# A four-layer transformer kernel: closing stage with weights loaded earlier, the last chunk kept in SBUF, and roots by Newton steps on DVE

### What does this kernel compute?

```python
# end of L1: r = expert output + input, per batch
y = (r - mu) * rsqrt(var + 1e-12) * gamma[expert] + beta[expert]
# L2
basis = gram_schmidt(U) @ gram_schmidt(V).T
pooled = y.mean(axis=1)                       # over all 2048 rows of a batch
h1 = relu(pooled @ gate_w1.T + gate_b1)
strength = sigmoid(h1 @ gate_w2.T + gate_b2) * sigmoid(safety_score)
feats = (y @ basis) @ basis.T[:, :32]
y2 = y + strength * (feats @ resp_w.T + resp_b + safety_bias)
# L3
hidden = gelu(y2 @ down_W.T + down_b)
hidden = hidden @ expert_W[domain].T + expert_b[domain] + domain_emb[domain]
z = hidden @ up_W.T + up_b + y2
out = (z - mean(z)) * rsqrt(var(z) + 1e-5) * ln_gamma + ln_beta
```

### Which lines change?

Weights loaded in the experts' stage, the last chunk kept, Newton roots.

The small weights move out of `finish` into a class `Small`, whose 18 and more loads are issued on SP's queue during the second expert chunk, into buffers that earlier stages used for other things (`late`, `spare`, `work`). The last expert chunk is neither normalised, stored nor summed in `ffn`; it stays in SBUF (`last_x`), and `finish` normalises it on DVE between the folding steps, while PE sums its tiles by matmuls with ones. The transposed weights are all moved out of PSUM by ACT instead of partly by DVE, and the order of the folding is new: the mean, the gate and `strength` come last. In the chunk loop the reciprocal root, before a square root on ACT and a reciprocal on DVE one chunk later, becomes a bit-trick guess and three Newton steps on DVE, in the same chunk, followed at once by the scaling. The last chunk is written in two halves. The biases of `row` are added after the chain of folds.

```diff
 # ffn, SP, in the loop over chunks n
+                    if n == n_first + 1:
+                        for to, what in last_loads:
+                            sp.dma_start(to, what).then_inc(late_in, 16)
+                    if n == n_all - 1:
+                        continue
...
-                sp.wait_ge(y_out.sem, y_out.at(n_all - 1))
+                sp.wait_ge(y_out.sem, y_out.at(n_all - 2))
+                sp.wait_ge(late_in, 16 * len(last_loads))
 # ffn, POOL
-                for n in range(n_first, n_all):
+                for n in range(n_first, n_all - 1):
 # ffn, DVE, behind the loop
-                y = x[(n_all - 1) % 2][:]
-                stats(y)
-                variance(1e-12)
-                normalise(n_all - 1, y, y).then_inc(normal.sem, 1)
-                dve.wait_ge(rows_in, 32 * (len(starts) - 1))
-                dve.drain()
-                scale(y)
-                dve.drain()
-                shift(y).then_inc(y_last, 1)
 # finish, SP
-                for dst, src in mats:
-                    sp.dma_start(dst, src).then_inc(mats_in, 16)
-                sp.dma_start(x[:, 0], x_v[0]).then_inc(x_in[0], 16)
...
+                for n in range(n_chunks - 1):
+                    sp.dma_start(x[n], x_v[n]).then_inc(x_in[n], 16)
+                for n in range(n_chunks - 1):
                     sp.wait_ge(y_ready.sem, y_ready.at(n))
-                    sp.dma_start(y_v[n], x[:, n]).then_inc(y_out, 16)
+                    sp.dma_start(y_v[n], x[n]).then_inc(y_out, 16)
+                for j in range(2):
+                    sp.wait_ge(y_half.sem, y_half.at(j))
+                    sp.dma_start(y_v[n_chunks - 1][:, 2 * j:2 * j + 2], last_x[:, 2 * j:2 * j + 2]).then_inc(y_out, 16)
 # finish, ACT
-                def root(n):
-                    act.wait_ge(var_ready.sem, var_ready.at(n))
-                    act.activation(sd[:, n % 2], var[:, n % 2], ACT.Sqrt).then_inc(sd_ready.sem, 1)
 # finish, DVE, new functions
+                def statistics(n, eps):
+                    for t in range(TPC):
+                        dve.bn_stats(st[:, t, :], x[n][:, t, :])
+                    dve.drain()
+                    for t in range(TPC):
+                        dve.bn_aggr(mv[:, t, :], st[:, t, :])
+                    dve.drain()
+                    dve.tensor_scalar(var[:], mv[:, :, 1], eps, None, ALU.add)
+                    dve.drain()
+                    dve.tensor_scalar(bits[:], var[:].bitcast(I32), 1, None, ALU.arith_shift_right)
+                    dve.drain()
+                    dve.tensor_scalar(bits[:], bits[:], -1.0, RSQRT_MAGIC, ALU.mult, ALU.add)
+                    dve.drain()
+                    guess = bits[:].bitcast(F32)
+                    for i in range(3):
+                        dve.tensor_tensor(rstd[:], guess, guess, ALU.mult)
+                        dve.drain()
+                        dve.scalar_tensor_tensor(out=rstd[:], in0=rstd[:], scalar=-0.5, in1=var[:], op0=ALU.mult, op1=ALU.mult)
+                        dve.drain()
+                        dve.scalar_tensor_tensor(out=guess if i < 2 else rstd[:], in0=rstd[:], scalar=1.5, in1=guess, op0=ALU.add, op1=ALU.mult)
+                        dve.drain()
+                def affine(t, g, b):
+                    v = last_x[:, t, :]
+                    dve.scalar_tensor_tensor(out=v, in0=v, scalar=mv[:, t, 0:1], in1=g[:], op0=ALU.subtract, op1=ALU.mult)
                     dve.drain()
+                    return dve.scalar_tensor_tensor(out=v, in0=v, scalar=rstd[:, t:t + 1], in1=b[:], op0=ALU.mult, op1=ALU.add)
 # finish, DVE, the last expert chunk beside the folding
+                statistics(n_chunks - 1, 1e-12)
+                affine(0, e_gain, e_beta).then_inc(last_tile.sem, 1)
+                dve.wait_ge(basis_done, 1)
+                dve.tensor_copy(b32T[:].rearrange("p c r -> p (c r)"), ps[:, 0, 0:KT * R]).then_inc(basis_ready, 1)
+                affine(1, e_gain, e_beta).then_inc(last_tile.sem, 1)
...
+                dve.wait_ge(rows_in, 16 * len(rows))
+                dve.tensor_tensor(resp_row[:], resp_row[:], bias2[:], ALU.add)
+                dve.wait_ge(sums_done, 1)
...
+                hidden_weights(0)
+                hidden_weights(1)
+                dve.wait_ge(rows_folded, 1)
+                response(0)
+                response(1).then_inc(batch_ready, 1)
 # finish, DVE, the loop over chunks and the end
                 for n in range(n_chunks):
                     gather(n)
-                    if n >= 1:
-                        normalise(n - 1)
-                normalise(n_chunks - 1)
+                    statistics(n, 1e-5)
+                    if n < n_chunks - 1:
+                        for t in range(TPC):
+                            last = dve.tensor_scalar(x[n][:, t, :], x[n][:, t, :], mv[:, t, 0:1], rstd[:, t:t + 1],
+                                                     ALU.subtract, ALU.mult)
+                        last.then_inc(scaled.sem, 1)
+                for j in range(2):
+                    affine(2 * j, gain, beta)
+                    affine(2 * j + 1, gain, beta).then_inc(y_half.sem, 1)
```

More of the change, by code:

```diff
@@ L796, in _, with out_proj @@
                         move(n - 1, 1)
-def out_proj(nc, d, s, ident, wo, sums, w1, w2, ahead, batches, seq, dim, heads, dff):
+def out_proj(nc, d, s, ident, wo, sums, w1, w2, ahead, late, spare, work, totals, batches, seq, dim, heads, dff):
     KT = dim // P
@@ L811, in out_proj @@
     LEAD = 3
+    assert ROWS == TPC + len(totals)
     HALVES = 2
@@ L1000, in _ @@
                     dve.wait_ge(out_done.sem, out_done.at(u))
-                    dve.tensor_tensor(x[:, u % ROWS], out[:, u % OUT, :], x[:, u % ROWS], ALU.add).then_inc(x1_ready.sem, 1)
+                    dve.tensor_tensor(x[u % ROWS], out[:, u % OUT, :], x[u % ROWS], ALU.add).then_inc(x1_ready.sem, 1)
                     if u == LN_AT:
@@ L1455, in finish @@
     n_chunks = batches * NCB
-    TR = TPC * R
-    assert TR == P
+    assert TPC * R == P and batches == 2
     x_v = s["x3"].rearrange("(n t p) c -> n p t c", p=P, t=TPC)
@@ L1460, in finish @@
     NDOM = d["L3_cond_expert_W"].shape[0]
+    gw1, down_w, up_w, resp_w = small.gw1, small.down_w, small.up_w, small.resp_w
+    cols, gb1, gb2, gw2, down_b = small.cols, small.gb1, small.gb2, small.gw2, small.down_b
+    exp_w, exp_b = small.exp_w, small.exp_b
+    SUM, GATED, GATE = 0, 64, 96
+    RSQRT_MAGIC = float(0x5F3759DF)
     with Kit(nc) as k:
-        x = k.sb("x_f", [P, n_chunks, TPC, dim])
+        x_f = k.sb("x_f", [P, n_chunks - 1, TPC, dim])
+        x = [x_f[:, n] for n in range(n_chunks - 1)] + [last_x[:]]
         xT = k.sb("xT_f", [P, KT, CH])
@@ L1599, in turn @@
                 def turn(n, t):
-                    if t == 0:
+                    if t == 0 and n < n_chunks - 1:
                         pe.wait_ge(x_in[n], 16)
@@ L1637, in rise, with total @@
                           .then_inc(sum_done.sem, 1)
+                def total(col, chunk):
+                    return pe.matmul(ps[:, 3, SUM + col:SUM + col + 1], chunk, ones[:, 0:1], start=True, stop=True)
+                for c in range(KT):
+                    last = pe.transpose(ps[:, 0, c * P:(c + 1) * P], up_w[:, c, :], ident[:])
+                last.then_inc(mat_turned.sem, 1)
+                for m in range(2):
+                    for c in range(KT):
+                        last = pe.transpose(ps[0:R, 4 + m, c * P:(c + 1) * P], X[:, m, :, c], ident[:])
+                    last.then_inc(mat_turned.sem, 1)
@@ new lines, in _ @@
+                for bank, mat in ((1, gw1), (2, down_w)):
+                    for c in range(KT):
+                        last = pe.transpose(ps[:, bank, c * P:(c + 1) * P], mat[:, c * P:(c + 1) * P], ident[:])
+                    last.then_inc(mat_turned.sem, 1)
+                for c in range(KT):
+                    last = pe.transpose(ps[:, 3, c * P:(c + 1) * P], resp_w[:, c].rearrange("p t r -> p (t r)"), ident[:])
+                last.then_inc(mat_turned.sem, 1)
+                pe.wait_ge(mat_moved.sem, mat_moved.at(0))
@@ new lines, in _ @@
+                pe.wait_ge(experts_ready, 1)
+                for b in range(batches):
+                    last = pe.matmul(ps[:, 6 + b, :], expert[:, b, :], upT[:], start=True, stop=True)
+                last.then_inc(out_folded, 1)
+                pe.wait_ge(mat_moved.sem, mat_moved.at(2))
+                for c in range(KT):
+                    last = pe.matmul(ps[:, 0, c * R:(c + 1) * R], uT[:, 1, c * P:(c + 1) * P], uT[:, 0, 0:R], start=True, stop=True)
+                last.then_inc(basis_done, 1)
@@ new lines, in _ @@
+                for b in range(batches):
+                    last = pe.matmul(ps[:, 4 + b, :], expert_wide[:, b, :], upT[:], start=True, stop=True)
+                last.then_inc(rows_folded, 1)
+                pe.wait_ge(mat_moved.sem, mat_moved.at(4))
+                for c in range(KT):
```

(207 more changed lines are left out.)

226 lines of the change are left out of this document (71 added, 155 removed).

### What did one profiled run look like?

The page is one execution under the profiler, slowest core; times in us unless marked ns, Lnnn a source line. Parts: engine busy times, 40 slices in busy tenths (PEclk is TensorE's granted clock), DMA queues, the critical chain, the costliest instruction groups (busy, mean ns, idle before and its releaser), DMA issues. The chain is left out here.

```text
span 4213.8 us, 88830 instructions
## 1 busy us (share of the span) xinstructions
PE 4026.4 (96%) x35668; PEld 3260.8 (77%) x35732; DVE 2813.4 (67%) x3675; ACT 2381.1 (57%) x3410; POOL 2376.4 (56%) x987
## 2 busy tenths in 40 slices
PE   6996999999999999999999988999999999999967
PEld 4885888888888788878888766888888888888843
DVE  5664888888888888888888764434344344554436
ACT  3554888888888788888888742223323211311113
POOL 1114999999999899999999602222222011121106
PEclk9998999999999999999999999999999999999978
DMA  5888999999999899998998672001001200210032
GB/s 204 296 287 303 336 343 324 348 333 334 340 333 344 303 332 334 338 337 312 326 336 324 220 252 69 20 21 41 20 21 50 78 21 21 100 38 30 11 114 80
DMA packets 296593, 871.70 MB, mean 207 GB/s; under 512 B 37732, under 2 KB 120676, under 8 KB 227748
## 3 DMA queue, kind: packets, MB, share of 16 engines
q1 hardware_dynamic: 283236, 845.74, 57.0%
q10 hardware_dynamic: 11952, 19.93, 1.4%
q0 software_dynamic: 1168, 3.02, 0.2%
HBM read 759.54 MB, written 109.05 MB: 206 GB/s over the span
## 5 line engine op out<-in xcount | busy, mean ns | idle before, releaser
L640 POOL TENSOR_TENSOR scores<-scores,mask 128x2048 f32<-128x2048 f32 (+1 forms) x512 | 1961.0, 3875 | 125.9 <-DMA scores<-in_fside_Bx16xSxS 125.5
L741 DVE CUSTOM_DVE_ANT_0 scores<-ps_s,scores 128x2048 f32<-128x2048 f32 x512 | 1173.3, 2292 | 243.6 <-PE ps_s L655 145.7
L665 PE MATMUL ps_t<-ident,scores 128*128 128x128 f32 x8192 | 1095.5, 277 | 0.7 <-DVE probsT L748 0.7
L665 PEld LDWEIGHTS ps_t<-ident,scores 128*128 128x128 f32 x8192 | 921.9, 141 | 168.4 <-ACT probsT L775 62.5
L767 ACT ACTIVATE scores<-scores,neg_top 128x2048 f32<-128x2048 f32 x512 | 1027.0, 2006 | 37.3 <-DVE neg_top L741 27.8
L1263 ACT ACTIVATE act_out<-up,b 128x512 f32<-128x512 f32 x256 | 176.0, 688 | 976.8 <-PE up L127 976.6
L655 PE MATMUL ps_s<-keys,queries 96*128 96x512 f32 x2048 | 624.5, 425 | 48.6 <-DVE neg_top L741 18.4
L748 DVE COPY probsT<-ps_t 128x512 f32<-128x512 f32 x1024 | 660.5, 686 | 7.2 <-PE ps_t L665 7.1
L775 ACT ACTIVATE probsT<-ps_t 128x512 f32<-128x512 f32 x1024 | 551.9, 589 | 33.0 <-PE ps_t L665 21.2
L700 PE MATMUL ps_pv<-probsT,values 128*32 128x128 f32 x16384 | 556.0, 276 | 1.1 <-DVE probsT L748 0.9
L700 PEld LDWEIGHTS ps_pv<-probsT,values 128*32 128x32 f32 x16384 | 418.6, 109 | 87.7 <-issue 87.3
(11 more groups left out here) (311 smaller groups left out, 5086.1 us busy)
## 6 DMA issues: line engine op xcount, KB each, us to landing
scores<-in_fside_Bx16xSxS SPq DMA_DIRECT2D x512, 1024.0 KB, 7.3
mask<-scratch_mask SPq DMA_DIRECT2D x128, 512.0 KB, 7.9
queries<-scratch_q SPq DMA_DIRECT2D x384, 64.0 KB, 3.4
keys<-scratch_k SPq DMA_DIRECT2D x96, 256.0 KB, 7.3
scratch_q<-parts SPq DMA_DIRECT2D x64, 256.0 KB, 4.5
scratch_k<-parts SPq DMA_DIRECT2D x64, 256.0 KB, 3.0
scratch_mask<-mask_rows SPq DMA_DIRECT2D x32, 512.0 KB, 5.0
xin<-in_x SPq DMA_DIRECT2D x8, 1024.0 KB, 7.1
```

What stands on the lines that cost most here:

```text
L640: pool.tensor_tensor(part, part, mask[:, it % 2, 0:pool_cols(n)], ALU.add).then_inc(masked.sem, 1)
L665: last = pe.transpose(ps_t[:, bank, i * P:(i + 1) * P], scores[:, slot, kt * P:(kt + 1) * P], ident[:])
L741: dve.tensor_tensor_reduce(out=part, in0=ps_s[:], in1=part, scale=-1.0, scalar=-LOW, op0=ALU.add, op1=ALU.min, accum_out=neg_top[:, n % HG ...
```

### How long did it take before?

| what | value |
| --- | --- |
| median of 3 runs | 4214.85 us (4208.83 to 4218.61) |
| profiled execution, own time | 4215.78 us |
| its span | 4213.8 us |
| PE busy | 4026.4 us, 96% |
| DVE busy | 2813.4 us, 67% |
| ACT busy | 2381.1 us, 57% |
| POOL busy | 2376.4 us, 56% |
| mean granted PE clock | 0.979 |

### Did it help?

About level: a run takes 0.4% less time than it did.

| what | before | after |
| --- | --- | --- |
| median of 6 runs | 4214.01 us (4208.83 to 4218.61) | 4196.62 us (4193.89 to 4198.99) |
| ratio to before, 95% interval | | 0.996 (0.9948 to 0.9972) |
| profiled execution, own time and span | 4215.78, 4213.8 us | 4198.99, 4197.2 us |

What follows compares the result with a forecast made beforehand. The prediction took the prologue and the loop over eight chunks to bound the kernel. Its terms summed as 4214.85 - 34 (prologue) + 14 (loop) - 5 (end) = 4190 us, range 4178 to 4203.

Steps and rivals of the forecast that it cites:

- the prologue: Last expert sum to first hidden product: DVE's chain alone remains, 25 us instead of 59, so the loop starts 34 us earlier.
- the loop: Eight-chunk loop: DVE's small operations stand still while POOL works; period 14.2 us instead of 11.85, six giving back some 14 us.
- The end: Last chunk: 11.29 us block becomes a wait for POOL, Newton, 6 us of affine, a smaller store; nearly 5 us less.
- The feared slower case: Chunk loop: DVE's whole 8.6 + 3 us alternates with POOL's 9.2 us, period 21 us, 4231 us; chance of slower 0.02.

### Why was the prediction right about the outcome and wrong about the prologue?

The main cause of the measured outcome: the small weights come earlier and the last expert chunk stays in SBUF, which shortens the way from the last expert addition to the first hidden product from 58.9 to 33.1 us. Newton steps on DVE then take 15 us back in the loop over the chunks. The time went from 4214.01 to 4196.62 us. Two rows of the kernel before show what fell away, the closing stage's first operation on DVE and its first transpose of a weight on PE:

```profile
4050.52 0.17 DVE L1799 MEMSET ones_f<- 128x128 f32 x1 [7.11 <-PEq L119]
...
4067.21 0.47 PE L1650 MATMUL ps_f<-ident,gw 128*128 128x128 f32 x1 [11.17 <-DMA resp_w_in<-in_L_cond_resp_w]
```

The stage began 17.8 us after the last expert addition, and the first transpose came 16.7 us later, behind the loads. After the change the stage begins 1.0 us after the addition, and PE's first transpose comes at once, at 4034.09. From the first transpose to the first hidden product it became longer, 32.2 instead of 24.4 us; the kept chunk is now normalised and summed there. So by these marks, an estimate, the kept chunk gives some 9 us net and the early loads 17.

- **The prologue was mis-sized, and this is the step that failed.** The prediction counted DVE's chain alone for the way to the first hidden product and put 25 us, 34 less than before; it took 33.1 us, 25.8 less. DVE waits for PE four times there in the changed kernel:

```profile
4047.62 0.21 DVE L1812 COPY mid<-ps_f 32x64 f32<-32x64 f32 x1 [0.81 <-PE ps_f L1647]
...
4053.52 0.28 DVE L1815 COPY mid_down<-ps_f 32x128 f32<-32x128 f32 x1 [4.20 <-PE ps_f L1660]
...
4059.11 0.18 DVE L1823 TENSOR_REDUCE pooled<-ps_f 128x4 f32<-128x20 f32 x1 [2.12 <-PE ps_f L1602]
...
4061.57 0.22 DVE L1829 TENSOR_SCALAR h<-ps_f,gb 128x2 f32<-128x2 f32 x1 [1.96 <-PE ps_f L1671]
```

Without these 9.1 us it would be 24.0 us, an estimate from these rows: DVE's own part was about right, and the term for PE was missing. What sets the length is PE's queue, which works without a pause from the first fold (4037.87) to the last column sum (4059.11), the second half of it at a granted clock of 0.50: sixteen column sums took 3.50 us there, against 1.79 just before at 0.96. With the column sums of three of the four tiles left out, and DVE's work as it was, the prologue fell to 29.0 us. How much the lower clock cost was not tried by itself. If the 11.5 us of PE work from 4047.58 to 4059.11 took half as long at the full clock, the prologue would be at most some 6 us shorter, an estimate from those rows; PE would then wait for DVE in places.
- **The early loads are as large as the whole gain.** With the weights loaded again at the start of the closing stage, and all else of the change kept, the prologue took 50.2 us and the kernel 4213.99 us, the time before the change. What is left of the change, the kept chunk and the shorter end, is worth about what the loop loses. None of these parts was tried by itself, without the early loads.
- **The loop was right in its mechanism, and close in size.** The prediction read from two operations of the kernel before, a variance of 1.64 us and four affine operations of 11.29 us beside POOL, that DVE's small operations stand still while POOL works, and gave a period of 14.2 us and 14 us in all. Measured: 14.09 us for the period of chunks 2 and 3, and 96.6 us instead of 81.2 us for the seven intervals between the first additions of neighbouring chunks, 15.4 us more. That the totals are so close is partly luck: six equal steps of 2.35 us were reckoned, and measured were five of 1.8 to 2.6 us and a last one of 4.4 us, as the last interval of the kernel before was only 10.0 us long (4173.74 to 4183.75). With POOL's work left out the variance fell from 3.98 to 0.17 us and seven periods to 82.6 us, at the same work on DVE: it is not DVE's load that costs.
- **Why the kernel before did not show it in its loop.** There the root of a chunk was taken one chunk later, so the scaling came behind the statistics of the next chunk, when POOL had just finished: its reciprocal started at 4132.75 and took 0.17 us, POOL's addition having ended at 4132.48:

```profile
4127.94 4.54 POOL L1594 TENSOR_TENSOR x_f<-x_f,beta 128x2048 f32<-128x2048 f32 x1 [0.18 <-POOL x_f L1590]
```

With root and scaling back on ACT's schedule, in the loop alone, seven periods took 81.1 us again and the kernel 4188.83 us, 7.8 us less than with the whole change.
- **The end was under-sized, to the good side.** A gain of nearly 5 us was forecast; from the first addition of the last chunk to the end it took 22.5 us instead of 30.1. The last chunk's eight affine operations (gain and beta, tile by tile) no longer stand beside POOL; before, the first four of them lasted 11.29 us there. In the changed kernel POOL's last addition has ended, at 4184.14, when the first of them starts:

```profile
4179.65 4.49 POOL L1556 TENSOR_TENSOR x_f<-x_f,beta 128x2048 f32<-128x2048 f32 x1 [0.18 <-POOL x_f L1552]
4186.88 0.75 DVE L1779 SCALAR_TENSOR_TENSOR spare<-spare,mv_f,gain 128x512 f32<-128x512 f32 x1
```

- **The sum.** Forecast was 25 us less, 4190 us; the marks in the traces give -25.8 + 0.9 + 15.4 - 7.6, 17.1 us less. The end, 2.6 us better than forecast, hid part of the prologue's miss of 8.2 us. The feared slower case, in which all of DVE's work alternates with POOL's, did not come: residual additions and statistics ran beside POOL at 2.48 and 2.47 us.

The Trainium skill, "SBUF — State Buffer", section "SBUF: two separate sides", says that VectorE and GpSimd share one pair of SBUF ports, held exclusively for a whole instruction by whichever starts first: a GpSimd operation, or a VectorE operation in a two-port mode or with two SBUF inputs, the latter only against a GpSimd operation that reads SBUF. This trace agrees: a variance of 4 elements on each partition lasted until POOL's 4.53 us addition ended, and the additions from PSUM did not wait. The waits are what the runs show; that the ports cause them is the skill's account.

### What carries over to other kernels?

Ahead of moving small operations to DVE, look where POOL's long operations fall: an operation of 0.17 us that lands inside one costs what is left of it (3.98 us here), and the order of the work, not its amount, decides (7.8 us net here). Loads that depend on nothing earlier belong into a stage with idle queues; here they were worth 17 us, the whole net gain: without them the kernel took 4213.99 us, as before the change. When a stretch is shortened on one engine, add up the queue of the others as well, at the clock that they will have in it.

### What did the runs show of the hardware that was not expected?

The granted clock of TensorE fell from 0.96 to 0.50 while PE's rows were busy without a pause: 7.50 of 7.50 us before the fall, on some sixty matmuls, four of 512 columns and the others of 1 to 128, and 11.58 of 11.60 us after it, on matmuls of 1 to 128 columns. When it rose again differed between kernels: the first hidden product took 5.95 us in the changed kernel, 6.09 us without POOL's work, and 3.67 us with the root back on ACT and with fewer column sums; at the full clock it takes 3.60 us. Between the kernels without POOL's work and with the root back on ACT that makes 2.4 us, and neither edit touches what comes before that product. What made the clock fall and rise where it did stays open.
